# Batch 0 of a gated cross-attention takes the transpose of the later batches, and the next x W moves ahead of the attention

### What is the reference?

```python
def _rmsnorm(x, w):
    var = jnp.mean(jnp.square(x), axis=-1, keepdims=True)
    return x * jax.lax.rsqrt(var + EPS) * w

# x (4, 512, 512), memory = ctx (4, 512, 256), W_mem (512, 256), W_gate (512, 1024), float32
memory_proj = jnp.einsum('bme,de->bmd', memory, W_mem)
scores = jnp.einsum('bnd,bmd->bnm', hidden_states, memory_proj) / jnp.sqrt(jnp.float32(D))
attn = jax.nn.softmax(scores, axis=-1)
memory_context = jnp.einsum('bnm,bmd->bnd', attn, memory_proj)
gate_input = jnp.concatenate([hidden_states, memory_context], axis=-1)
gate = jax.nn.sigmoid(jnp.einsum('bnf,df->bnd', gate_input, W_gate) + b_gate)
fused = hidden_states + gate * memory_context
return _rmsnorm(fused, norm_w)
```

### What does the change do?

Batch 0 now takes the same way as the others: `flip`, `store_blocks`, `load_moved`, and no transposes on TensorE. TensorE's order after the first products becomes one gate tile, the scores (tile by tile, both halves of one tile together), both halves of W x gate weights, the other gate tile, x W of batch 1, attention of batch 0. In each later batch x W of the batch after next stands ahead of the attention. The gate weights' second half gets buffers of its own in place of the second x buffer, the PSUM banks are dealt out anew, and the lists of ScalarE, VectorE, GpSimd and SyncE are reordered to fit: among them, GpSimd finishes a batch's rows before it splits the next ctx, and the last epilogue scales row tile 1 one operation later. In the diff below the removal of the identity matrix and of three semaphores is left out.

```diff
...
         wg1_hi, wg1_lo = hi_lo("wg1", [P, KD, D])
-        wg2_hi, wg2_lo = xt_hi[:, 1, :, :], xt_lo[:, 1, :, :]
+        wg2_hi, wg2_lo = hi_lo("wg2", [P, KD, D])
         wgm_hi, wgm_lo = hi_lo("wgm", [P, KE, D])
...
         xw_bank = [work[0], work[1]]
-        tile_bank = [work[2], work[3], work[0], work[1]]
         ct_bank = [work[2], work[3]]
-        wgm_bank = [gate[2], gate[3]]
-        context_bank = [work[2], work[3], work[0], work[1]]
+        tile_bank = work
+        context_bank = work
+        wgm_bank = [gate[3], work[0]]
         last_context_bank = [work[0], work[1], work[2], work[3], work[1]]
...
             def store_blocks(b, h):
-                sp.wait_ge(flip_done, TN * (b - 1) + PAIR * (h + 1))
-                if b > 1:
-                    sp.wait_ge(moved_loaded[h], 16 * (b - 1))
+                sp.wait_ge(flip_done, TN * b + PAIR * (h + 1))
+                if b > 0:
+                    sp.wait_ge(moved_loaded[h], 16 * b)
                 for q in range(QN):
...
             def load_moved(b, h):
-                sp.wait_ge(blocks_stored[h], 16 * QN * b)
-                sp.wait_ge(pt_ready, TN * b)
+                sp.wait_ge(blocks_stored[h], 16 * QN * (b + 1))
+                if b > 0:
+                    sp.wait_ge(pt_ready, TN * b)
                 sp.dma_start(moved[:, h].rearrange("p q t s i -> p (q t s i)"),
...
                 sp.dma_start(wgt_raw[:, k, :], w_gate_t[:, k, :]).then_inc(wg1_loaded[k], 16)
+            load_ctxt(0)
             for i in range(2):
...
                 sp.dma_start(wgt_raw[:, ks, :], w_gate_t[:, ks, :]).then_inc(wg2_loaded[i], 16)
-            load_ctxt(0)
             load_ctx(0)
...
             load_ctxt(1)
+            load_ctx(1)
+            for h in range(TN // PAIR):
+                store_blocks(0, h)
+            for h in range(TN // PAIR):
+                load_moved(0, h)
+            load_xt(2)
             sp.dma_start(bias[:, :], b_gate.partition_broadcast(P)).then_inc(bias_loaded, 16)
...
             sp.dma_start(normw[:, :], norm_w.partition_broadcast(P)).then_inc(normw_loaded, 16)
-            load_ctx(1)
-            load_xt(2)
             load_ctxt(2)
...
             for b in range(B - 1):
-                if b + 2 < B:
-                    load_ctx(b + 2)
                 if b + 3 < B:
...
                     sp.dma_start(out[b, n * P:(n + 1) * P, :], rows[:, n, :]).then_inc(stored[n], 16)
+                if b + 2 < B:
+                    load_ctx(b + 2)
                 if b + 3 < B:
...
             remainders_of_ctxt(1)
+            remainders_of_xt(2)
             for b in range(B - 1):
+                finish_rows(b)
                 remainders_of_ctx(b + 1)
                 if b + 2 < B:
-                    remainders_of_xt(b + 2)
-                finish_rows(b)
-                if b + 2 < B:
                     remainders_of_ctxt(b + 2)
+                if b + 3 < B:
+                    remainders_of_xt(b + 3)
             finish_last_rows(B - 1)
...
                 nc.scalar.activation(wg1_hi[:, k, :], wgt_raw[:, k, :], ACT.Copy).then_inc(wg1_hi_done, 1)
-            for k in range(KD):
+            def wg2_first_part(k):
                 act.wait_ge(wg2_loaded[k // 2], 16)
...
-            def xt_first_parts(b, ks):
+            def xt_first_parts(b):
                 act.wait_ge(xt_loaded, 16 * b)
-                if b == 1:
-                    act.wait_ge(wgm_done, KE)
-                else:
+                if b > 1:
                     act.wait_ge(xt_used, b - 1)
-                for k in ks:
+                for k in range(KD):
                     nc.scalar.activation(xt_hi[:, b % 2, k, :], xt_raw[:, k, :], ACT.Copy).then_inc(xt_hi_done, 1)
...
-            def pt_first_part_from_bank(n):
-                act.wait_ge(pt_done, n + 1)
-                nc.scalar.activation(pt_hi[:, :, n * P:(n + 1) * P],
-                                     tile_bank[n][:, :].rearrange("p (m j) -> p m j", j=P), ACT.Copy)\
-                    .then_inc(pt_hi_done, 1)
-
             def pt_first_part(b, n):
-                act.wait_ge(moved_loaded[n // PAIR], 16 * b)
+                act.wait_ge(moved_loaded[n // PAIR], 16 * (b + 1))
                 nc.scalar.activation(in_tile_order(pt_hi, n), moved[:, n // PAIR, :, n % PAIR], ACT.Copy)\
...
             ctxt_first_parts(0)
+            wg2_first_part(0)
+            wg2_first_part(1)
             for e in range(KE):
                 xw_first_part(0, e)
+            wg2_first_part(2)
+            wg2_first_part(3)
             ctx_first_parts(0)
-            wgm_first_part(0)
+            xt_first_parts(1)
             for n in range(TN):
                 exponentials(0, n)
+            wgm_first_part(0)
             wgm_first_part(1)
-            xt_first_parts(1, range(KD))
-            for n in range(TN):
-                pt_first_part_from_bank(n)
+            ctxt_first_parts(1)
             act.wait_ge(wmt_loaded, 16)
...
                     .then_inc(wmt_hi_done, 1)
-            ctxt_first_parts(1)
+            for n in range(TN):
+                pt_first_part(0, n)
+            for e in range(KE):
+                xw_first_part(1, e)
+            xt_first_parts(2)
...
                 c_first_parts(b)
-                ctx_first_parts(b + 1)
-                xw_first_part(b + 1, 0)
-                if b + 2 < B:
-                    xt_first_parts(b + 2, range(3))
-                xw_first_part(b + 1, 1)
-                if b + 2 < B:
-                    xt_first_parts(b + 2, range(3, KD))
                 for n in range(TN):
...
                 square(b, 2)
+                ctx_first_parts(b + 1)
                 pt_first_part(b + 1, 0)
...
                     ctxt_first_parts(b + 2)
+                if b + 3 < B:
+                    xt_first_parts(b + 3)
+                if b + 2 < B:
+                    for e in range(KE):
+                        xw_first_part(b + 2, e)
             c_first_parts(B - 1)
...
                                          start=k == 0, stop=False)
+                    pe.wait_ge(wm_ready, k + 1)
+                    for e in range(KE):
+                        es = slice(e * P, (e + 1) * P)
+                        nc.tensor.matmul(xw_bank[e][:, :], wm_lo[:, k, es], xt_hi[:, 0, k, :],
+                                         start=False, stop=False)
                     pe.wait_ge(xt_ready, k + 1)
...
                         es = slice(e * P, (e + 1) * P)
-                        nc.tensor.matmul(xw_bank[e][:, :], wm_hi[:, k, es], xt_lo[:, 0, k, :],
-                                         start=False, stop=False)
-                    pe.wait_ge(wm_ready, k + 1)
-                    for e in range(KE):
-                        es = slice(e * P, (e + 1) * P)
-                        last = nc.tensor.matmul(xw_bank[e][:, :], wm_lo[:, k, es], xt_hi[:, 0, k, :],
+                        last = nc.tensor.matmul(xw_bank[e][:, :], wm_hi[:, k, es], xt_lo[:, 0, k, :],
                                                 start=False, stop=k == KD - 1)
...
             def xw(b):
-                pe.wait_ge(xt_ready, KD * (b + 1))
-                if b > 1:
-                    pe.wait_ge(v_done, TN * (b - 1))
-                for e in range(KE):
-                    for k in range(KD):
+                if b == 1:
+                    pe.wait_ge(wgm_ready, KE)
+                    pe.wait_ge(exp_done, 2)
+                else:
+                    pe.wait_ge(v_done, TN * (b - 2) + 2)
+                for k in range(KD):
+                    pe.wait_ge(xt_ready, KD * b + k + 1)
+                    for e in range(KE):
                         last = xw_part(b, e, k)
-                    last.then_inc(xw_done, 1)
+                        if k == KD - 1:
+                            last.then_inc(xw_done, 1)
...
                 ns = slice(n * P, (n + 1) * P)
-                if b == 0:
-                    pe.wait_ge(wgm_ready, n - 1)
-                else:
+                if b > 0:
                     pe.wait_ge(z_done, TN * (b - 1) + n + 1)
+                elif n == TN - 1:
+                    pe.wait_ge(wgm_ready, 1)
                 for k in range(KD):
...
-            def scores(b, n, e):
+            def scores(b, n):
                 ns = slice(n * P, (n + 1) * P)
                 if n == 0:
-                    pe.wait_ge(xw_ready, KE * b + e + 1)
-                    pe.wait_ge(ctxt_ready, KE * b + e + 1)
-                if n < 2 and e == 0 and b > 0:
-                    pe.wait_ge(ct_ready, KE * (b - 1) + n + 1)
-                if n == TN - 1 and e == 0:
                     pe.wait_ge(xw_ready, KE * (b + 1))
-                last = product(tile_bank[n][:, :], xw_hi[:, e, ns], xw_lo[:, e, ns],
-                               ctxt_hi[:, e, :], ctxt_lo[:, e, :], e == 0, e == KE - 1)
-                if e == KE - 1:
-                    last.then_inc(scores_done, 1)
-
-            def all_scores(b):
```

(129 more changed lines are left out.)

### What does the profiler show before the change?

The page is one execution under the profiler, slowest core; times in us unless marked ns, Lnnn a source line. Parts: engine busy times, 40 slices in busy tenths (PEclk is TensorE's granted clock), DMA queues, the critical chain, the costliest instruction groups (busy, mean ns, idle before and its releaser), DMA issues.

```text
span 174.0 us, 2085 instructions
## 1 busy us (share of the span) xinstructions
PE 164.8 (95%) x728; PEld 134.3 (77%) x728; DVE 97.5 (56%) x171; ACT 78.2 (45%) x165; POOL 71.1 (41%) x80
## 2 busy tenths in 40 slices
PE   7999999969999999999999999999999999999950
PEld 2688888848888888888888888888888888888840
DVE  0687475252259979303269969111389878026682
ACT  2568657373644259004742278014151473114542
POOL 1000912832980098901950298604100593002931
PEclk9999999999999999999999999999999999999995
DMA  3999768063126782473301864450003766510033
GB/s 108 295 369 410 294 230 347 0 241 121 28 98 241 192 265 90 178 229 137 112 8 34 221 227 158 125 205 0 0 0 98 164 226 241 184 57 0 6 129 112
DMA packets 12923, 26.88 MB, mean 154 GB/s; under 512 B 1264, under 2 KB 5104, under 8 KB 12528
## 3 DMA queue, kind: packets, MB, share of 16 engines
q1 hardware_dynamic: 12768, 26.61, 45.8%
q10 hardware_dynamic: 144, 0.13, 0.2%
HBM read 19.40 MB, written 7.34 MB: 154 GB/s over the span
## 4 chain that ended last, share of the span: by engine, by line
PE 90%; POOL 3%; DVE 2%; issue 2%; ACT 1%; POOLq 0%; DVEq 0%; ACTq 0%
PE work L532 15%; PE work L534 15%; PE work L533 15%; PE gate L532 12%; PE gate L534 12%; PE gate L533 12%; PE gate L685 3%; POOL rows L321 1%; PE work L551 1%; PE work L556 1%; PE gate L572 1%; PE gate L568 1%; PE work L561 1%; PE gate L577 1%; PE work L627 1%
## 5 line engine op out<-in xcount | busy, mean ns | idle before, releaser
L321 POOL TENSOR_TENSOR rows<-v,rows 128x512 f32<-128x512 f32 x12 | 15.5, 1295 | 47.5 <-DVE v L783 47.4
L735 DVE TENSOR_TENSOR ct_lo<-work,ct_hi 128x512 fp32r<-128x512 f32 x8 | 5.5, 692 | 29.8 <-ACT ct_hi L458 29.8
L532 PE MATMUL gate<-wg_hi,xt_hi 128*128 128x512 f32 x56 | 21.9, 391 | 0.0
L534 PE MATMUL gate<-wg_hi,xt_lo 128*128 128x512 f32 x56 | 21.8, 389 | 0.0
L533 PE MATMUL gate<-wg_lo,xt_hi 128*128 128x512 f32 x56 | 21.8, 389 | 0.0
L303 POOL TENSOR_TENSOR ctxt_lo<-ctxt_raw,ctxt_hi 128x512 fp32r<-128x512 f32 x8 | 13.6, 1721 | 20.0 <-ACT ctxt_hi L395 20.0
L458 ACT ACTIVATE ct_hi<-work 128x512 fp32r<-128x512 f32 x8 | 4.8, 598 | 32.4 <-PE work L534 32.4
L418 ACT ACTIVATE z<-z 128x512 f32<-128x512 f32 (+1 forms) x17 | 10.0, 601 | 20.0 <-DVE z L775 20.0
L303 POOL TENSOR_TENSOR ctx_lo<-ctx_raw,ctx_hi 128x512 fp32r<-128x512 f32 x8 | 10.2, 1291 | 20.0 <-ACT ctx_hi L404 20.0
L303 POOL TENSOR_TENSOR xt_lo<-xt_raw,xt_hi 128x512 fp32r<-128x512 f32 x12 | 15.1, 1298 | 7.0 <-ACT xt_hi L413 6.7
L441 ACT ACTIVATE prob<-work,neg_max 128x512 f32<-128x512 f32 x16 | 10.9, 688 | 12.7 <-DVE neg_max L760 12.7
(11 more groups left out here) (95 smaller groups left out, 391.7 us busy)
## 6 DMA issues: line engine op xcount, KB each, us to landing
rows<-x_dram SPq DMA_DIRECT2D x4, 1024.0 KB, 6.0
out_dram<-rows SPq DMA_DIRECT2D x15, 256.0 KB, 2.1
xt_raw<-x_t_dram SPq DMA_DIRECT2D x3, 1024.0 KB, 4.7
blocks<-raw_then_blocks SPq DMA_DIRECT2D x24, 128.0 KB, 2.3
raw_then_blocks<-blocks SPq DMA_DIRECT2D x6, 512.0 KB, 4.1
ctxt_raw<-ctx_t_dram SPq DMA_DIRECT2D x4, 512.0 KB, 3.9
ctx_raw<-ctx_dram SPq DMA_DIRECT2D x4, 512.0 KB, 5.8
xt_raw<-x_t_dram SPq DMA_DIRECT2D x4, 256.0 KB, 5.3
```

The costliest lines, as they stand in the source:

```text
L321: nc.gpsimd.tensor_tensor(rows[:, n, cols], v[:, n % 2, cols], rows[:, n, cols], ALU.add)\
L532: nc.tensor.matmul(bank, w_hi, m_hi, start=start, stop=False)
L534: return nc.tensor.matmul(bank, w_lo, m_hi, start=False, stop=stop)
L735: nc.vector.tensor_tensor(lo, whole, hi.bitcast(F32), ALU.subtract).then_inc(done, 1)
```

### How fast was the old version?

| | |
|---|---|
| time, median of 3 runs | 176.02 us (175.88 to 176.27) |
| time of the profiled execution | 176.14 us |
| its span in the profile | 174.0 us |
| PE busy | 164.8 us (95%) |
| DVE busy | 97.5 us (56%) |
| ACT busy | 78.2 us (45%) |
| POOL busy | 71.1 us (41%) |
| DMA moved | 26.88 MB, mean 154 GB/s |
| chain that ended last | PE 90%; POOL 3%; DVE 2%; issue 2%; ACT 1% |

### What happened to the run time?

Run time went up by 2.2%.

The changed kernel takes 179.95 us (179.15 to 181.13) against 176.13 us; the ratio is 1.0224, 95% interval [1.0152, 1.0296]. It is slower by about 3.8 us, where 2.7 us of gain were forecast. Where the executions of one kernel differ by more than 1.5%, its ratio goes by the faster ones alone, while median and range are of all.

The account below looks back on a forecast made before the run. TensorE, busy 95% of the span, was taken to bound the kernel: 3.6 us leave its list, a new wait of about 0.9 us comes, so 2.7 us gained from 176.13 us, giving 173.3 us, between 172.3 and 175.0.

Parts of the forecast that it names:

- 2.7 us of gain: Whole kernel: 3.6 us leave TensorE's list in batch 0, a new wait of about 0.9 us comes.
- The mechanism of the gain: Batch 0 on TensorE: first eight transposes (0.79 us), other transposes and the wait (2.8 us) go, together 3.6 us.
- the 1.67 us wait: TensorE before batch 0's attention, kernel before: its one wait, for the remainder of the transposed probabilities.
- 13.6 us of matmuls: Batch 0, between scores and attention: 60 matmuls hiding the way through DRAM; TensorE reaches the attention at about 38.7 us.
- the arrival of the transposed probabilities: Batch 0, after the way through DRAM and last splits: ready near 39.6 us, a new wait of about 0.9 us.
- some tenths: Last batch, without x W of a later batch: splits of ctx behind the finished rows may cost some tenths of a us.
- The last flip would end at 29.7 us: Batch 0 on VectorE: last row maximum at about 25.8 us, last flip ending near 29.7, paced from batch 1.
- The load back would take 4.1 us: Batch 0's way through DRAM: after the stores land, loading the transposed probabilities back takes 4.1 us.
- The rival, a round trip of twice its length, at 179.7 us: Batch 0: round trip takes twice its 6.4 us of landing, wait becomes 7.3 us; chance of slower 0.06.

### Why was the prediction wrong?

The mechanism of the gain was right: the transposes and the 1.67 us wait left TensorE's list, and 13.6 us of matmuls stood between the scores and the attention. The step that failed was the arrival of the transposed probabilities, forecast for 39.6 us and measured at 43.7, and with it the size given to the last batch, "some tenths", which measured 2.0 us.

**The main cause is that VectorE's remainders with both inputs in SBUF and its scalings, of probabilities and of rows, slow down beside GpSimd's splits, and the new order puts these splits beside VectorE's work on the critical chain.** When GpSimd's splits were moved out of VectorE's way in batch 0 and in the last batch, with ScalarE's part of the last batch's split moved early too, the load of the next batch's ctx moved back in its queue to allow it, and the other later loads as the change had them, the ratio to the kernel before fell from 1.022 to 0.984, and the time from 179.95 to 174.04 us, near the forecast 173.3. Between the two traced executions 4.9 us of the span went; 1.0 of them lies in a block load that happened to land sooner (5.27 us in place of 6.31), and up to 0.9 may be ScalarE's.

- *The last flip would end at 29.7 us.* It ended at 31.4. The forecast put VectorE at the last row maximum of batch 0 at 25.8 us; it got there at 27.47, and from there on it kept the pace forecast from batch 1. In batch 0 GpSimd splits ctx and the next x from 18.6 to 27.3 us; VectorE's last two weight remainders took 3.20 us in place of 1.28 and two normalises 1.03 and 1.39 in place of 0.49. With these splits held until the softmax was normalised, the last row maximum started at 25.82 and the flip ended at 29.75, as forecast. The forecast looked at every engine's place in the order and at no pair of engines.
- *The load back would take 4.1 us, as the median.* The second took 6.3 with the next loads issued from 0.4 us behind it, and 4.35 with those held, which alone brought the time to 177.42 us. But it took about 4.3 us in a run with those loads half a microsecond behind it, and 5.3 in another; what decides is open. It is a second cause, and an unsteady one: in the changed kernel's trace it holds 2.2 of the 4.1 us by which the probabilities were late in batch 0, VectorE's delay before the last flip 1.7.
- *The last batch's later split of ctx may cost some tenths.* The cost came by the same collision: the split fell on VectorE's row scaling (3.11 us in place of 2.07) and the last probability remainders (2.37 in place of 1.29). Besides, ScalarE's part of the split stood before its work on the probabilities and held VectorE for 0.90 us. TensorE waited 1.8 us. With the split done early again on both engines, these durations and the wait were as before; what each engine's part would do alone was not run.
- *The rival, a round trip of twice its length, at 179.7 us.* It named the right time for the wrong reason: the stores took 2.6 us to land where 2.3 were forecast, one of two loads was late by 2.2, and the rest of the loss did not lie on the way through DRAM.
- *The wait of 1.4 us for the combined gate weights*, which nobody forecast, cost nothing by itself: where it was gone but the probabilities were still late, so that the attention started at 43.28 us in place of 43.79, the time stayed at 179.7 us.

The Trainium skill, page "SBUF — State Buffer", section "Who interferes with whom", says that a VectorE instruction with two SBUF inputs, or one in a two-port mode such as `tensor_scalar` can enter, contends with a GpSimd instruction that reads SBUF, and that the one that issues second blocks until the first is done. The traces agree on which instructions suffer: the two-input remainders and the normalises stretched by 0.5 to 1.1 us each, less than one GpSimd split (1.3 to 1.7 us), while the row maximum from PSUM (0.68 us) and the block transpose (0.70 us) kept their lengths beside GpSimd, and so did, where GpSimd was held back and ran later, a remainder with one input in PSUM (0.65 us). That one of the two blocks the other fully is not shown by them.

### What carries over to other kernels?

When a change brings an engine's work onto the critical chain, take its durations from a stretch with the same neighbours, and lay the timelines of VectorE and GpSimd on top of each other: work that is free on its own engine can cost its neighbour double. Moving the offender only helps if its new place is free as well; here the first move only shifted the stretch from the softmax to the remainders of the probabilities, further down the same chain. And a duration that differs from run to run, as that of a load with other loads behind it, goes into a forecast with its spread, not with its median alone.

### What did the runs show of the hardware?

- Both sides pay: the GpSimd splits took 1.42 to 1.73 us each beside VectorE and 1.25 to 1.3 alone; VectorE's four remainders took 6.82 us beside GpSimd's back-to-back splits and 2.6 alone.
- TensorE's clock after a wait ahead of the attention of batch 0, in one traced execution each: after 1.33 and 2.19 us without work the granted clock stayed at 1.00 (2.4 GHz); after 3.25, 3.48 and 4.33 us it fell to 1.2 GHz at the attention's first matmul or within a microsecond of it, and the attention took 7.3 us in place of 5.7; in the changed kernel, after 3.32 us, it did not fall. So a wait of some 3.3 us cost 1.6 us more in two of these traces than in a third.
- The spread of the changed kernel's own times goes with that clock: the mean granted clock was 0.994 in its executions of 179.15 and 179.20 us, and 0.984 and 0.979 in those of 180.70 and 181.13. In the kernel with only the last batch's split done early it was 0.990 to 0.996 in the four executions up to 176.94 us and 0.974 to 0.984 in the six from 178.06 us on. Where in the longer executions of the changed kernel the clock fell is not shown, since only one of 179.15 us was traced.
